# Low parts of the weight chunks: split between VectorE and GpSimd, or on VectorE whole

### What is the reference?

```python
def enc(W1, b1, g, be, W2, b2):                 # 2048 -> 2048 -> 4 states of 512
    h = gelu(_ln(x @ W1.T + b1, g, be), approximate=False)
    return (h @ W2.T + b2).reshape(Bsz, 4, 512)
sr, si = enc(er_...), enc(ei_...)
qr, kr, vr = (heads(sr @ W.T + b) ...)          # qi, ki, vi from si; 8 heads of 64
ar = qr.kr + qi.ki ;  ai = qi.kr - qr.ki        # 4 x 4 scores per head
w = softmax(sqrt(ar**2 + ai**2 + 1e-08) * HD ** (-0.5))
out_r, out_i = w @ vr, w @ vi
attn_r, attn_i = out_r @ Wo_r.T + bo_r, out_i @ Wo_i.T + bo_i
R = attn_r @ int_Wr - attn_i @ int_Wi ;  I = attn_r @ int_Wi + attn_i @ int_Wr
f = cos(phase differences of all pairs of states) * strength
sup_r, sup_i = sum_j f * R_j, sum_j f * I_j     # then divided by their norm
mr, mi = sup_r @ meas_Mr.T - sup_i @ meas_Mi.T, sup_r @ meas_Mi.T + sup_i @ meas_Mr.T
z = gelu(_ln(sqrt(mr**2 + mi**2) @ post_W.T + post_b, ...))
y = relu(relu([z, r_x] @ W_top1 + b_top1) @ W_top2 + b_top2) @ W_top3
```

### Which lines change?

GpSimd computes no low part of a weight chunk any more. VectorE computes every one in a single instruction (the chunk WO + 1 in two, as before), and one semaphore takes the place of two. Chunks that were whole on GpSimd get a place in VectorE's program; GpSimd's other work keeps its order.

```diff
-def pool_columns(c):
-    if c == WO:
-        return 1024
-    if c == WO + 1:
-        return 0
-    if c == MEAS + 1:
-        return 1024
-    if c >= INT + 4:
-        return width(c)
-    if c == TOPX[2]:
-        return 1408
-    if c == TOPX[3]:
-        return width(c)
-    return 704
...
 # SyncE, before it loads chunk c
-                    sp.wait_ge(lo_pool, pool_lows(c - RAWS))
-                    sp.wait_ge(lo_dve, dve_lows(c - RAWS))
+                    sp.wait_ge(lo_done, c - RAWS + 1)
...
 # GpSimd
-            for c in range(K_I):
-                low(c)
-                i = c - W1[0][-1] - 11
-                if 0 <= i < 4:
-                    hidden_low(0, i)
-                if c == W2_I[1]:
-                    for i in range(4):
-                        hidden_low(1, i)
-                i = c - W2_I[PR_AT - 1]
-                if i == 0:
-                    pool.wait_ge(bias_lo, 1)
-                    pool.wait_ge(qkv_rows, state_at(1, N - 1))
-                if i in (0, 3, 6, 9):
-                    score_product(q[0], k_[0], 2 + i // 3 % 2, i // 6 * 2, i // 6 * 2 + 2)
-            for c in (K_I, Q_I, V_R):
-                low(c)
+            for e in range(2):
+                for i in range(4):
+                    hidden_low(e, i)
+            pool.wait_ge(bias_lo, 1)
+            pool.wait_ge(qkv_rows, state_at(1, N - 1))
+            for i in (0, 3, 6, 9):
+                score_product(q[0], k_[0], 2 + i // 3 % 2, i // 6 * 2, i // 6 * 2 + 2)
...
 # GpSimd: every later low(...) between scores, values and dots is left out
...
 # TensorE, before it uses chunk c
-                pe.wait_ge(lo_pool, pool_lows(c))
-                pe.wait_ge(lo_dve, dve_lows(c))
+                pe.wait_ge(lo_done, c + 1)
...
 # VectorE
             def low(c):
-                at = slice(pool_columns(c), width(c))
-                if at.start == at.stop:
-                    return
-                low_columns(c, at).then_inc(lo_dve, 1)
+                low_columns(c, slice(0, width(c))).then_inc(lo_done, 1)
...
                 score(1, q[1], k_[1], n, m0, m1)
-                if u in (4, 6):
-                    low({4: V_I, 6: TOPX[2]}[u])
+                if u in (3, 6, 8):
+                    low({3: V_I, 6: TOPX[2], 8: TOPX[3]}[u])
                 pool_score(2, n, m0, m1)
...
             split_low(T_O[2] + 1, 1, ot_hi[:, 1], ot_lo[:, 1])
+            low(INT + 4)
             square_sum(0)
...
             pair_low(T_O[3], ot_hi, ot_lo)
+            low(INT + 5)
             subtract(1)
             square_sum(1)
+            low(INT + 6)
             zeros(1)
...
             pair_low(T_A[3], ot_hi, ot_lo)
+            low(INT + 7)
             dve.wait_ge(pair_pool, 1)
...
+            low(MEAS)
             subtract(3)
...
+            low(POST)
             dve.wait_ge(norm_out, 1)
...
+            low(TOPZ)
             dve.wait_ge(prow_loaded, 64)
...
+            low(TOP2_AT)
             for h in range(2):
                 dve.wait_ge(top_done, h + 1)
```

More of the change, by code:

```diff
@@ L250, in build @@
         raw_loaded = [sem(f"raw_loaded{i}") for i in range(RAWS)]
-        hi_done, lo_pool, lo_dve, w_used = sem("hi_done"), sem("lo_pool"), sem("lo_dve"), sem("w_used")
+        hi_done, lo_done, w_used = sem("hi_done"), sem("lo_done"), sem("w_used")
         consts, consts_loaded, cols_loaded = sem("consts"), sem("consts_loaded"), sem("cols_loaded")
@@ L327, in link @@
                 pool.wait_ge(pool_step, done[0])
[L329 to L332, removed]
-                    return
-                pool.wait_ge(hi_done, c + 1)
-                pool.tensor_tensor(lo[:, 0:n], raw[:, c % RAWS, 0:n], hi[:, 0:n].bitcast(F32), ALU.subtract)\
-                    .then_inc(lo_pool, 1)
             pool.memset(ident[:, :], 0.0).then_inc(consts, 1)
@@ L396, in _ @@
                 score_product(q[0], k_[0], n, m0, m1)
-                if u in (4, 7, 8):
-                    low({4: V_I, 7: TOPX[2], 8: TOPX[3]}[u])
-            low(WO)
             def values(n):
@@ L424, in _ @@
             pool.wait_ge(o_pool, 1)
-            low(INT)
             values(1)
-            low(INT + 1)
-            low(INT + 2)
             values(2)
             values(3)
-            low(INT + 3)
-            low(INT + 4)
             def dot(j, n, b_ri):
@@ L441, in dot @@
                 return pool.tensor_tensor(c, c, t, ALU.add)
-            low(INT + 5)
-            low(INT + 6)
             pool.wait_ge(wo_done, 2 * N)
@@ L447, in _ @@
             dot(0, 1, u_ri).then_inc(pair_pool, 1)
-            low(INT + 7)
             pool.wait_ge(inv_done, 3)
@@ L454, in _ @@
             pool.tensor_tensor(u_ri[1][:, 2, :], z_ri[1][:, 2, :], zt[:, 1, :], ALU.mult).then_inc(u_done, 1)
-            low(MEAS)
             pool.wait_ge(u_done, 3)
@@ L465, in _ @@
             pool.tensor_tensor(iw[:, 0, :], iw[:, 0, :], iw[:, 1, :], ALU.add).then_inc(iw_pool, 1)
-            for c in range(MEAS + 1, CHUNKS):
-                low(c)
         @block.scalar
@@ L1366, in _ @@
             first_low(1, 0)
-            low_columns(WO + 1, slice(CW // 2, CW)).then_inc(lo_dve, 1)
+            low_columns(WO + 1, slice(CW // 2, CW)).then_inc(lo_done, 1)
             first_low(1, 1)
```

### What did one profiled run look like?

How to read it: one execution, slowest core, us unless ns; L and a number is a source line. 1 busy time by engine, 2 the same in 40 slices (tenths; PEclk the granted TensorE clock), 3 DMA queues, 4 the chain that set the end, 5 groups by cost and what they waited for, 6 DMA issues and landing times.

```text
span 538.7 us, 4818 instructions; the slowest of 8 cores (529.8 to 538.7 us)
## 1 busy us (share of the span) xinstructions
PE 450.3 (84%) x1801; PEld 358.5 (67%) x1801; DVE 400.6 (74%) x305; ACT 253.3 (47%) x241; POOL 389.5 (72%) x154
## 2 busy tenths in 40 slices
PE   0789999979999999797899996474599998597973
PEld 0567888867888888565688885252478876345863
DVE  1459568786445675899997899999994399998261
ACT  3485656655657556364472450533215565111430
POOL 6888897799999726999856899699960652845050
PEclk9988888878888899799899999698868888775876
DMA  8998999868999842577795012323240252100000
GB/s 220 329 323 286 333 332 324 283 234 293 326 333 327 285 154 78 181 265 256 268 316 196 1 78 89 146 90 144 78 156 1 79 146 79 39 0 1 2 0 0
DMA packets 14170, 95.22 MB, mean 177 GB/s; under 512 B 2090, under 2 KB 2218, under 8 KB 2756
## 3 DMA queue, kind: packets, MB, share of 16 engines
q1 hardware_dynamic: 14020, 94.91, 52.5%
q0 software_dynamic: 128, 0.01, 0.0%
HBM read 94.91 MB, written 0.00 MB: 176 GB/s over the span
## 4 chain that ended last, share of the span: by engine, by line
PE 42%; DVE 27%; POOL 19%; DMA 4%; issue 3%; ACT 3%; SPq 0%; POOLq 0%; DVEq 0%; ACTq 0%
POOL w_lo L335 10%; PE ps L719 8%; PE ps L721 8%; PE ps L723 8%; POOL prod_p L368 6%; PE ps L701 5%; PE ps L703 4%; PE ps L702 4%; DMA raw<-w 4%; DVE w_lo L1050 4%; DVE wj L1340 3%; DVE prod_v L1263 3%; POOL hs_lo L357 2%; POOL q_r L393 1%; DVE row L1089 1%
## 5 line engine op out<-in xcount | busy, mean ns | idle before, releaser
L335 POOL TENSOR_TENSOR w_lo<-raw,w_hi 128x704 fp32r<-128x704 f32 (+3 forms) x87 | 257.6, 2975 | 86.5 <-ACT w_hi L486 85.7
L486 ACT ACTIVATE w_hi<-raw 128x2048 fp32r<-128x2048 f32 (+1 forms) x87 | 165.5, 1904 | 113.7 <-PE ps L723 55.9
L1050 DVE TENSOR_TENSOR w_lo<-raw,w_hi 128x1344 fp32r<-128x1344 f32 (+1 forms) x78 | 160.0, 2065 | 66.7 <-ACT w_hi L486 66.4
L719 PE MATMUL ps<-w_hi,x_hi 128*128 128x512 f32 x128 | 40.4, 444 | 19.6 <-POOL w_lo L335 18.9
L719 PE MATMUL ps<-w_hi,hs_hi 128*128 128x512 f32 x128 | 40.1, 440 | 13.2 <-POOL w_lo L335 8.0
L719 PEld LDWEIGHTS ps<-w_hi,x_hi 128*128 128x128 f32 x128 | 27.4, 220 | 26.8 <-POOL w_lo L335 20.3
L719 PEld LDWEIGHTS ps<-w_hi,hs_hi 128*128 128x128 f32 x128 | 26.2, 214 | 23.4 <-POOL w_lo L335 10.8
L368 POOL TENSOR_TENSOR prod_p<-q_r,k_r 128x1024 f32<-128x1024 f32 (+1 forms) x13 | 37.5, 2891 | 4.2 <-DVE k_r L1211 3.9
L721 PE MATMUL ps<-w_lo,x_hi 128*128 128x512 f32 x128 | 39.3, 435 | 0.0
L721 PE MATMUL ps<-w_lo,hs_hi 128*128 128x512 f32 x128 | 39.0, 432 | 0.0
L723 PE MATMUL ps<-w_hi,x_lo 128*128 128x512 f32 x128 | 38.7, 430 | 0.0
(11 more groups left out here) (244 smaller groups left out, 860.3 us busy)
## 6 DMA issues: line engine op xcount, KB each, us to landing
raw<-w SPq DMA_DIRECT2D x88, 1024.0 KB, 6.6
raw<-x SPq DMA_DIRECT2D x1, 1024.0 KB, 7.5
raw<-top SPq DMA_DIRECT2D x1, 512.0 KB, 3.2
prow<-post_rows SPq DMA_DIRECT2D x1, 256.0 KB, 6.6
g_row<-post_rows SPq DMA_DIRECT2D x1, 256.0 KB, 6.9
be_row<-post_rows SPq DMA_DIRECT2D x1, 256.0 KB, 6.7
w3row<-w_row SPq DMA_DIRECT2D x1, 128.0 KB, 6.7
bias_raw<-bias SPq DMA_DIRECT2D x2, 52.0 KB
```

The source lines that it names most:

```text
L335: pool.tensor_tensor(lo[:, 0:n], raw[:, c % RAWS, 0:n], hi[:, 0:n].bitcast(F32), ALU.subtract)\
L486: act.activation(hi[:, 0:width(c)], raw[:, c % RAWS, 0:width(c)], ACT.Identity).then_inc(hi_done, 1)
L719: pe.matmul(bank(base + b), a_hi[:, k, :], hi[:, at[b]], start=k == 0, stop=False)
L1050: return dve.tensor_tensor(lo[:, at], raw[:, c % RAWS, at], hi[:, at].bitcast(F32), ALU.subtract)
```

### How fast was the old version?

| | before |
|---|---|
| time, median of 3 runs (lowest to highest) | 534.65 us (533.96 to 536.39) |
| profiled execution, span of its slowest core | 538.7 us |
| busy: TensorE matmul / VectorE / ScalarE / GpSimd | 450.3 / 400.6 / 253.3 / 389.5 us |
| chain that ended last: TensorE / VectorE / GpSimd / DMA | 42% / 27% / 19% / 4% |
| of it GpSimd's low parts / VectorE's low parts | 10% / 4% |
| HBM read | 94.91 MB, 176 GB/s over the span |

### What happened to the run time?

New time over old: 0.9461, so faster.

| | before | after |
|---|---|---|
| time, median (lowest to highest) | 534.63 us (533.96 to 536.39) | 505.97 us (505.48 to 506.67) |
| ratio, 95% interval | | 0.9461 [0.9439, 0.9484] |
| profiled execution, span of the slowest core | 538.7 us | 504.9 us |
| busy: TensorE / VectorE / ScalarE / GpSimd | 450.3 / 400.6 / 253.3 / 389.5 us | 411.6 / 407.8 / 252.0 / 137.0 us |

The kernel became 28.7 us faster, 5.4%. GpSimd lost 252 us of busy time, and VectorE gained only 7 us, though it now computes every low part.

A forecast was written before the change was run, and what follows sets the result against it. TensorE and loads set the pace to about 185 us, then waits lay mainly on GpSimd (to 330 us), then VectorE. Stage gains of 3, 3, 4, 3, 8 and 2 sum to 23 us less: 512 us, range 499 to 528.

The forecast's parts named there:

- VectorE's own work: Low parts on VectorE: about 89 whole chunks at up to 2.38 us make 212 us instead of 160.0, 52 us more.
- VectorE slow whenever GpSimd reads and writes the same memory: VectorE's low parts and weight updates: some 39 of 160 us are disturbance; one place of two updates gives back 4.4 us.
- Encoder layers: Second layer of the imaginary encoder: 3 us won; the encoder before it: 3 more.
- Attention scores: Attention score stage: its chain loses GpSimd's parts, 4 us won.
- Softmax: Softmax's first sum, 3.25 us for a small tile, and its neighbours: 3 us won.
- Attention values and weights of the superposition: From attention values on: some 23 us more VectorE work, about half hidden; about 20 us given back; 8 us won.
- The end: End of the kernel: 2 us won.
- The rival: Score and value stages: VectorE stays disturbed, 23 us enter the chain, 10 us relief, about 548 us; chance of slower 0.08.

### Why was the prediction right in sum, and where its terms missed?

The main cause: GpSimd's subtractions read the memory whose ports VectorE needs, and while one of them ran, VectorE's two-input instructions stood still, and the other way round: GpSimd's parts of 704 columns, 1.68 us at the least, took 2.76 us in the mean. With these subtractions replaced by memsets of the same columns, as long as undisturbed subtractions, with all waits kept, the kernel before went from 536 to 481.7 us; with subtractions that nobody waits for added to the changed kernel, it went from 506.0 to 524.3 us, and with memsets there to 508.0 us. The change, 534.6 to 506.0 us, took the subtractions away and paid for it with longer work on VectorE.

- Faster by 23 us, to 512 us (499 to 528): measured 28.7 us, to 506.0 us. The direction and the mechanism held. That the sum came within a fifth is in part luck: the term of the scores was 6 us too high and that of the end 7 us too low.
- VectorE's own work, 160 us of low parts to 212 us: measured 212.5 us. A whole chunk, estimated at no more than 2.38 us, takes 2.29 us undisturbed and 2.46 us in the mean, since GpSimd's products still disturb it. VectorE as a whole is busy only 7 us more (400.6 to 407.8), so its other work became some 45 us shorter, which is the disturbance taken away.
- VectorE slow whenever GpSimd reads and writes the same memory: only the reading counts for two-input instructions. Beside GpSimd's memsets, which only write, a part of 1344 columns takes 1.56 us, the undisturbed time.
- Encoder layers, 6 us: measured 8.5 us between two profiled executions at granted clocks of 0.924 to 0.939 before and 0.949 to 0.963 after. 5.9 us of it came in the first 181 us, which the forecast had left to the pace of TensorE and of the loads; with the split put back in the first 260 us alone, the first layers ended at 181.6 us again, and the kernel took 515.5 us, 9.5 us more than with the change.
- Attention scores, 4 us won: wrong, this stage became 1.8 us longer. That is the step that failed. The forecast took GpSimd's parts out of the stage's chain and put nothing in their place. Before, two of them stood there, with 2.69 and 4.21 us. After the change the chain there lies on VectorE, and three of its whole low parts stand in it between products and reductions, with 2.33, 3.16 and 2.20 us: the chain lost GpSimd's parts and got VectorE's.
- Softmax, 3 us: measured 4.1 us. Its first sum fell from 3.25 to 0.29 us, as read from the trace.
- Attention values and weights of the superposition, 8 us: measured 9.6 us.
- The end, 2 us: measured 9.2 us, the term that was mis-sized most. Only the last subtractions of GpSimd had been counted against it. Two sums of 512 columns on the path, 2.8 and 3.8 us before, take 0.69 us each, 5.2 us less together; two steps of the last layer norm, 2.83 and 2.64 us before, take 0.75 and 0.88 us, 3.8 us less; the whole low part that VectorE now computes ahead of them costs 2.3 us. TensorE's granted clock in the 25 us behind the weights was 0.73 to 0.93 on the cores before and 1.00 on all after. Before, five cores at 0.87 to 0.93 took 47.5 to 47.8 us from the weights to the last reduction, and three at 0.73 to 0.80 took 49.4 to 50.3 us; so between cores of one kernel the clock weighs 2 or 3 us there, and its share of the 9.2 us was not isolated.
- The rival, that GpSimd's remaining products keep VectorE disturbed and the longer queue costs 13 us net: the disturbance is there (an add of 512 columns takes 3.99 us beside a GpSimd product and 0.69 us alone), but it ate only part of the relief.
- A theory by which GpSimd's parts were slow links by themselves, and not a disturbance: it fell with the memsets in their place, which keep the links at 1.77 us for 704 columns, as long as the fastest subtraction (1.68 us). That the parts, stretched by VectorE, were also links that TensorE waited for is not excluded; how much of the gain came from that side and how much from VectorE's shorter work was parted only for the last third of the kernel, where reads that nobody waits for cost 18 us.
- A theory by which an idle GpSimd gives TensorE a higher clock, and that is the gain: the unchanged kernel, at granted clocks of 0.924 to 0.939, still took 529.6 to 534.7 us on its cores, and the changed one 500.3 to 504.9 us at 0.949 to 0.963. By the slopes of span against clock within the unchanged kernel, that difference is worth some 2 to 9 us (an estimate).

The Trainium skill's "GPSIMD Engine Reference", section "Elementwise — side-by-side cycle accounting", gives 4497 ns on GpSimd and 2293 ns on VectorE for an add of 2048 columns. The traces agree, with 4.58 us for a GpSimd subtraction of 2048 columns at a place where VectorE stood nearly idle and 2.29 us for the same on VectorE. With turns of whole instructions, a column moved from GpSimd to VectorE occupies the shared ports for half as long, which fits that VectorE could take the work and be hardly busier (7 us).

### What carries over to other kernels?

An elementwise instruction with two memory inputs that is given to GpSimd to relieve VectorE is paid for by VectorE: look for VectorE instructions whose durations spread (0.69 to 3.99 us for one shape) and that end shortly after an instruction of GpSimd. If they do, the split gives little parallel work; count both engines' two-input instructions as one queue, in which GpSimd's columns cost twice. When work is moved, put its new duration into the chain of each stage that it enters, and not only the old one out of it.

### What did the runs show of the hardware that had not been expected?

A GpSimd memset does not hold up VectorE's two-input subtraction at all (1.56 us beside it), but it does hold up a one-input VectorE instruction (the mask of 512 columns took 1.37 us beside a memset, 0.43 us alone). VectorE instructions with one input from the accumulator memory of TensorE stay at 0.69 us for 512 columns even where GpSimd reads (0.69 and 0.68 us beside subtractions of GpSimd that were added to the changed kernel): the low parts made from it took between 0.41 us (256 columns) and 0.69 us in every kernel here.
